# Copies of the values in four buffers instead of three, in a decoder layer on one Trainium2 core

## The chip, the cores and the metric

The kernel runs on one core of one Trainium2 chip. Its time is the device time of one launch in microseconds (us). Before the change three launches took 1444.77, 1449.1 and 1452.68 us, so the median is 1449.1 us. Nothing is split over cores: all engines named below belong to this one core. PE is the matrix engine (TensorE), DVE the vector engine, ACT the scalar engine, POOL is GpSimd, and SP is the engine that here does nothing but issue DMAs.

## The reference, cut to what matters

One decoder layer on x of 4 x 512 x 512 in float32: a recurrent attention with a state for each head, a cross attention on 64 context rows for each batch element, and a feed forward network with quantised weights and a Walsh-Hadamard transform. The change touches the recurrence. There are 32 heads, 8 key rows and 16 value columns for each head.

```python
x = x + attn(_layernorm(x)); x = x + xattn(_layernorm(x), ctx_512); x = x + ffn(_layernorm(x))

def step(S, inp):                       # inside attn, over the 512 time steps
    rt, kt, vt, dt = inp
    kv = kt[..., :, None] * vt[..., None, :]
    ot = jnp.einsum('bhk,bhkv->bhv', rt, S + bonus[None, :, :, None] * kv)
    return (S * dt[..., :, None] + kv, ot)

def h_bitlinear(x, w):                  # inside ffn: its input is transformed first
    return jnp.einsum('bsh,oh->bso', act_quant(fwht(x)), weight_quant(w))
```

## The kernel before, in words

The 512 time steps of each batch element are cut in two chunks of 256 steps (`C`), so there are eight chunks, n = 0 to 7. A chunk goes through a front (layer norm, token mixing, the projections r, w, k, v and g), the scan (the recurrence and its output projection), a cross attention and the feed forward network (together the back). The work is skewed over turns. In one turn (`turn(scan, back, ahead)`, called by `steps`) three chunks are in hand: the scan of chunk n, the back of chunk n - 1, and the front of chunk n + 1, which also does the first two scan units of chunk n + 1. Each engine runs its own list of turns. The turns with the scans of chunks 1 to 6 stand in a loop whose body holds two of them, the odd chunk first; so the work on an odd chunk's scan begins just behind the start of a loop pass. The scan of chunk 0 goes with the preparation of the weights, that of chunk 7 with the last turn but one.

The scan of one chunk has eight units, u = 0 to 7. For each unit the same four things happen:

- SP issues four DMAs (`repeat_values`, L371) that copy rows of `vT` eight times over the partitions into a buffer named by `vrep(n, u)`. This is a unit's copy.
- POOL multiplies the buffer in place by the keys (`f_products`, L1757).
- DVE runs four scans over the buffer (`f_states`, L1410) and multiplies the states by r (`f_outputs`, L1426), and where the chunk is even it puts the last states by (L1430).
- PE sums over the key rows (`f_reduce`, L594, eight matmuls for a unit).

`vrep` has three buffers: units 0, 3 and 6 use the place `XQ` (in chunk 0 the place `SL`), units 1, 4 and 7 use `mix[0]`, units 2 and 5 use `mix[1]`. The two `mix` buffers also hold the mixed inputs of the projections: that of r is in `mix[0]`, that of g, the last one, in `mix[1]`. Hence the waits in SP's list: the copy of unit 0 waits until v is read out, that of unit 1 until the projection r is done, that of unit 2 until the second half of the projection g (the last gate) is done, and each later copy until the scan of the unit three before it is done (`scanned`). SP's list is in program order, and one turn of it is: copies of units 4 to 7, the load of x, the load of the keys of the cross attention (L350), copies of units 0 to 3 of the next chunk, and then the store of the finished chunk (L422), which waits until DVE has added the feed forward output (`k_out`, L1556).

Around the scan the other engines are interleaved by hand with the cross attention of chunk n - 1. PE takes the four score products (`k_scores`, L436 with `gv`) between the reductions of the units. DVE takes their maxima (L1469), one after each of the units 2 to 5, and then the reciprocals of the sums (`k_sums`, L1475), the first ahead of unit 6 and the second ahead of unit 7. POOL's list is: products of units 1 to 5, the bonus (L1762), products of units 6 and 7, then `k_attn(k, 0)` (L1777), the bonus, `k_attn(k, 1)`. PE's next steps are the transposes of the attention weights (L661), which wait for `k_attn`, then the reduction of unit 6, the first four heads' pairs of the attention output (L674), the reduction of unit 7, the second transposes, and the rest of L674.

`HT` is the place of `hT`, which holds the transposed units of the Hadamard transform in the feed forward network. `k_hadamard` fills it twice for each chunk (ACT, L1081), and its last reader is the product that PE puts into the bank of ("y", 1, 3). While the weights are being quantised (the turn ahead of the loop) the raw weights lie over the same place; `wq_done` counts the nine quantised pieces (`quantize`, L1299).

Of the kernel before, what the change touches and what calls it, by code (L numbers as in the profile page):

```python
# [90 lines left out]
def decoder_layer(nc, x, ctx_t, ctx_roll, pack, pairs, ffn, out):  # L91
    COL, PACK_W = packing()
    ctx = ExitStack()
    with ctx:
# [111 lines left out]


        def vrep(n, u):

            if u % 3:  # L210
                return mix[u % 3 - 1]
            at = SL if isinstance(n, int) and n == 0 else XQ
            return area(at, 1024).rearrange("p (c t) -> p c t", c=4)

        VREP_USES = [3, 3, 2]

        class Stat:
            def __init__(self, at):
# [55 lines left out]
        def read_out(phase, step, *name):  # L274
# [5 lines left out]
                 "x_in0", "x_in1", "g_in0", "g_in1", "v_in0", "v_in1", "y_out0", "y_out1",  # L280
                 "zeroed", "quant", "kv1_done", "kv_done", "prep", "asum_done", "wm_done", "wq_done", "gn2_done", "wv_sum", "wv_mean", "wv_centred",
                 "stats_f", "aggr_f", "std_f", "rstd_f", "nmr_f", "xn_f", "stats_b", "aggr_b", "std_b", "rstd_b", "nmr_b", "xn_b",
                 "edge", "kept", "delta_done", "xz_done", "mixed", "mixed_k", "gtanh", "rkb_done", "vrep_in0", "vrep_in1", "vrep_in2",
                 "kv_ready", "s0_set", "scanned", "rs_ready", "carried",
                 "red_part", "bt_done", "sq_done", "rsd_done", "gna_done",
                 "og_done", "mx_done", "rc_done", "attn_done", "small", "qm_done", "xq_done",
# [22 lines left out]
        def _(sp):  # L309
# [40 lines left out]
                    sp.dma_start(gv[:, k, :, :], gd[b, 4 * k:4 * k + 4, :, :].rearrange("h p n -> p h n")  # L350
                                 ).then_inc(s[f"g_in{k}"], 16)

            def repeat_values(n, units, after=None):
                for u in units:
                    m, vg = u // 4, u % 4
                    if u == 0:

                        if after is not None:
                            sp.wait_ge(*after)
                        sp.wait_ge(*read_out("front", n, "v", 1))  # L360
                    elif u == 1:

                        sp.wait_ge(*filled("front", n, "r"))
                    elif u == 2:

                        sp.wait_ge(*filled("front", n, "g", 1))
                    else:
                        sp.wait_ge(s["scanned"], 7 * n + u - 2)
                    for vv in (0, 2, 1, 3):
                        row = 32 * vv + vg % 2  # L370
                        sp.dma_start(vrep(n, u)[:, vv, :],  # L371
                                     vT[row:row + 31:2, 2 * m + vg // 2, :].unsqueeze(1).to_broadcast([16, HK, C])
                                     ).then_inc(s[f"vrep_in{u % 3}"], 16)

            def load_v(n, b, k):

# [3 lines left out]
            def turn(scan, back, ahead):  # L380
                n, k = number(scan), number(back)
                cross_now = scan and back
                cross_last = scan and not ahead
                quantize_now = scan and not back
                if scan:
                    repeat_values(n, range(4, 6))
                if quantize_now:
                    load_x(*ahead)
                    ship(4)
                if scan:  # L390
                    repeat_values(n, range(6, 8))
                if quantize_now:
                    ship(5)
                    ship(6)
                    sp.wait_ge(s["scanned"], 7)
                    load_matrix(0, range(1, 3))
                    ship(7)
                if ahead and back:
                    sp.wait_ge(*read_out("front", k, "wo", 1))
                    load_x(*ahead)  # L400
                if scan and not back:
                    load_matrix(1, range(3))
                    load_matrix(2, range(3))
                    for u in range(2):
                        sp.wait_ge(s[f"v_out{u}"], 64 * (NPAIR // 2))
                        sp.wait_ge(s[f"g_out{u}"], 16 * (NPAIR // 2))
                    load_g(0)
                if cross_now:
                    sp.wait_ge(*filled("back", k, "xo", 1))
                    load_g(scan[0])  # L410
                if cross_last:
                    for half in range(2):
                        load_v(n, scan[0], half)
                if not scan and not back:
                    for pair in range(4):
                        ship(pair)
                if ahead:
                    repeat_values(number(ahead), range(0, 4), (s["asum_done"], 24) if quantize_now else None)
                if back:
                    b, h = back  # L420
                    sp.wait_ge(*read_out("back", k, "dn", 1))
                    sp.dma_start(out[b, C * h:C * h + C, :].rearrange("(i p) n -> p i n", p=P), xs[:, h, :, :]  # L422
                                 ).then_inc(s[f"y_out{h}"], 16)
# [1306 lines left out]
        def _(gp):  # L1730
# [19 lines left out]
            def f_products(n, units):  # L1750
                for u in units:
                    m = u // 4
                    if u == 0:
                        gp.wait_ge(*read_out("front", n, "k"))
                    gp.wait_ge(s[f"vrep_in{u % 3}"], 64 * VREP_USES[u % 3] * n + 64 * (u // 3 + 1))
                    kv = vrep(n, u)
                    g.tensor_tensor(kv, kv, kT[:, m, :].unsqueeze(1).to_broadcast([P, 4, C]), ALU.mult  # L1757
                                    ).then_inc(s["kv_ready"], 1)
# [171 lines left out]
```

## Time and profile before

| | |
|---|---|
| launches, median | 1449.1 us (1444.77 to 1452.68) |
| profiled execution | 1451.74 us, span 1449.9 us |
| mean granted clock of TensorE | 0.885 of full speed |
| PE busy | 1127.7 us, 78% |
| DVE busy | 887.4 us, 61% |
| ACT busy | 548.8 us, 38% |
| POOL busy | 319.8 us, 22% |
| DMA | 126.70 MB, mean 87 GB/s |
| chain that ended last | PE 41%, DVE 21%, issue 11%, DMA 8%, ACT 8%, SP 6%, POOL 5% |

No engine is busy all the time, and the shares are means over stages that differ. The chain that ended last goes back and forth between PE and DVE, with short stretches on the copies: DMA work<-work has 4% of it and the POOL product L1757 has 3%. So the busy shares don't tell what one copy is worth. That has to be read in the stage in which the copies are waited for.

### The profile page before, as it was taken

To read this page: it belongs to the slowest core of one execution; us is meant where nothing else is said; L and a number is where in the kernel's file an instruction comes from. 1 tells how busy PE (TensorE), PEld (TensorE's weight loads), DVE (VectorE), ACT (ScalarE), POOL (GpSimd) and SP (SyncE) were. 2 spreads that over 40 slices of the span, in tenths; PEclk is the share of its full clock that TensorE was granted. 3 is DMA by queue.
4 is the path that set the end of the run, shared out by engine and by line. 5 is a ranking of instruction groups with operands and counts; after the bars stand their busy time and mean duration, and the time that the engine had idled before them with its cause. 6 is when DMAs were issued, how large, how long until landed. Compare 5 with 4: busy or idle time off the path is not lost.

```text
span 1449.9 us, 15383 instructions
## 1 busy us (share of the span) xinstructions
PE 1127.7 (78%) x5014; PEld 659.7 (45%) x5014; DVE 887.4 (61%) x1424; ACT 548.8 (38%) x1240; POOL 319.8 (22%) x200
## 2 busy tenths in 40 slices
PE   6992846147577998897989898979898899878665
PEld 3561423035234744573457345734573466335343
DVE  3440932166967686677567847774778576755353
ACT  2110112334242634363435344434444354454432
POOL 1011210003422142124212512151225213401000
PEclk9896876669789999899999999989999989999787
DMA  7444453336320062016101610251025104220000
GB/s 295 160 154 153 118 180 131 109 116 213 94 89 26 16 160 88 1 30 176 59 1 30 174 59 0 46 160 59 1 57 148 59 1 102 88 87 29 15 1 15
DMA packets 63609, 126.70 MB, mean 87 GB/s; under 512 B 5408, under 2 KB 38432, under 8 KB 59040
## 3 DMA queue, kind: packets, MB, share of 16 engines
q1 hardware_dynamic: 61504, 110.92, 24.8%
q10 hardware_dynamic: 2016, 14.68, 3.1%
q8 instruction: 46, 0.75, 0.2%
q14 instruction: 43, 0.35, 0.1%
HBM read 71.05 MB, written 20.97 MB: 63 GB/s over the span
## 4 chain that ended last, share of the span: by engine, by line
PE 41%; DVE 21%; issue 11%; DMA 8%; ACT 8%; SPq 6%; POOL 5%; DVEq 0%; ACTq 0%; POOLq 0%
PE bank L436 17%; PE bank L674 8%; DMA work<-work 4%; PE bank L720 4%; DMA wf<-in_pairs 3%; POOL work L1757 3%; SPq L339 3%; DVE work L1534 3%; DVE work L1410 3%; DVE work L1533 2%; PE bank L534 2%; ACT work L931 2%; SPq L371 2%; DVE work L1365 2%; DMA work<-in_ffn 2%
## 5 line engine op out<-in xcount | busy, mean ns | idle before, releaser
L436 PE MATMUL bank<-work,wp 128*128 128x256 f32 (+2 forms) x960 | 239.5, 407 | 28.9 <-DVE work L1365 14.6
L1410 DVE TENSOR_TENSOR_SCAN work<-bank,work 128x256 f32<-128x256 f32 x256 | 171.3, 733 | 85.5 <-POOL work L1757 80.8
L436 PEld LDWEIGHTS bank<-work,wp 128*128 128x128 f32 (+2 forms) x960 | 180.0, 192 | 82.7 <-issue 43.1
L1757 POOL TENSOR_TENSOR work<-work 128x1024 f32<-128x1024 f32 x64 | 153.1, 2397 | 261.9 <-DMA work<-work 261.9
L436 PE MATMUL bank<-wf,work 128*128 128x512 bf16 (+1 forms) x800 | 196.3, 400 | 11.9 <-issue 4.5
L1748 POOL TENSOR_TENSOR work<-work 128x512 f32<-128x512 f32 x64 | 75.5, 1200 | 400.0 <-DVE work L1365 400.0
L436 PEld LDWEIGHTS bank<-wf,work 128*128 128x128 bf16 (+1 forms) x800 | 81.6, 105 | 120.1 <-issue 26.1
L674 PE MATMUL bank<-gv,work 128*128 128x512 f32 x256 | 121.8, 621 | 0.0
L436 PE MATMUL bank<-gv,work 128*128 128x512 f32 x256 | 117.6, 603 | 1.1 <-ACT work L1028 0.8
L1037 ACT ACTIVATE work<-bank,st 128x64 f32<-128x64 f32 x256 | 76.4, 329 | 99.3 <-DVE st L1469 99.3
L594 PE MATMUL bank<-work,wp 128*32 128x256 f32 x512 | 45.8, 437 | 73.9 <-DVE work L1381 54.7
L1540 DVE TENSOR_REDUCE st<-work 128x1 f32<-128x2048 f32 x16 | 36.6, 2286 | 81.2 <-ACT work L1087 81.2
L1534 DVE TENSOR_TENSOR work<-work 128x1024 f32<-128x1024 f32 x64 | 84.9, 1327 | 0.0
L720 PE MATMUL bank<-wp,work 128*128 128x128 f32 x512 | 73.3, 294 | 13.8 <-ACT work L1081 13.8
L1533 DVE TENSOR_TENSOR work<-work 128x1024 f32<-128x1024 f32 x64 | 82.9, 1295 | 1.3
L534 PE MATMUL bank<-zx,wp 32*128 32x256 f32 x320 | 69.5, 417 | 16.9 <-DVE work L1365 12.9
L1426 DVE TENSOR_TENSOR work<-work,bank 128x1024 f32<-128x1024 f32 x64 | 78.0, 1219 | 1.7
L674 PEld LDWEIGHTS bank<-gv,work 128*128 128x128 f32 x256 | 48.6, 200 | 60.1 <-issue 60.1
L720 PEld LDWEIGHTS bank<-wp,work 128*128 128x128 f32 x512 | 66.6, 203 | 19.3 <-ACT work L1081 15.6
L1519 DVE TENSOR_TENSOR work<-work,bank 128x512 f32<-128x512 f32 x64 | 41.8, 682 | 52.9 <-ACT work L1072 41.4
L436 PEld LDWEIGHTS bank<-gv,work 128*128 128x128 f32 x256 | 46.2, 189 | 59.5 <-issue 59.3
L436 PE MATMUL bank<-wp,work 128*128 128x512 f32 x128 | 60.0, 623 | 10.4 <-POOL work L1771 10.4
(143 smaller groups left out, 1550.9 us busy)
## 6 DMA issues: line engine op xcount, KB each, us to landing
work<-work SPq DMA_DIRECT2D x256, 128.0 KB, 2.5
gv<-g_scratch SPq DMA_DIRECT2D x16, 1024.0 KB, 7.5
wf<-in_pairs SPq DMA_DIRECT2D x8, 1792.0 KB, 17.6
gv<-v_scratch ACTq DMA_DIRECT2D x14, 1024.0 KB, 5.3
v_scratch<-wf SPq DMA_DIRECT2D x32, 256.0 KB
g_scratch<-gv SPq DMA_DIRECT2D x8, 1024.0 KB, 16.5
work<-in_ffn SPq DMA_DIRECT2D x6, 1088.0 KB, 5.1
work<-in_ffn SPq DMA_DIRECT2D x3, 1920.0 KB, 6.9
```

Source lines behind the costliest of these rows:

```text
L436: last = mm(dst, l, r, start=(n == 0), stop=(n == len(pairs_) - 1), **kw)
L534: last = mm(job.bank[:, C * a:C * a + C], wx2[r:r + RLO, k // 4, (2 * j + a) * P:(2 * j + a) * P + P], zx[r:r + RLO, k, :], start=True, st ...
L594: last = mm(ps[32 * vv:32 * vv + 32, C * (vg // 2):C * (vg // 2) + C], selw[:, 32 * e:32 * e + 32], state[u % 2][:, vv, 0:C], start=(e == ...
L674: last = mm(job.bank[:], cross(n).aT[i][:, h, :], gv[:, h // 4, h % 4, :], start=(h == 0), stop=(h == 7))
L720: last = mm(ps[:, a * P:a * P + P], hT[:, j % 2, a * P:a * P + P], had, start=True, stop=True)
L1037: last = f(cross(n).et[i][:, XL * head:XL * head + XL], job.bank[:, XL * h:XL * h + XL], ACT.Exp, bias=mx[:, q, h:h + 1], accum_out=sm[:, ...
L1410: last = v.tensor_tensor_scan(S[:, vv, 1:C + 1], decay.bank[:, C * m:C * m + C], vrep(n, u)[:, vv, :], S[:, vv, 0:1], ALU.mult, ALU.add)
L1426: v.tensor_tensor(S[:, :, 0:C], S[:, :, 0:C], r.bank[:, C * m:C * m + C].unsqueeze(1).to_broadcast([P, 4, C]), ALU.mult).then_inc(s["rs_re ...
L1533: v.tensor_tensor(dst[:, :, 0, :], src[:, :, 0, :], src[:, :, 1, :], ALU.add)
L1534: v.tensor_tensor(dst[:, :, 1, :], src[:, :, 0, :], src[:, :, 1, :], ALU.subtract).then_inc(s["bfly"], 1)
L1748: g.tensor_tensor(a, a, xT[:, 2 * j:2 * j + 2, 1:C + 1], ALU.add).then_inc(s["mixed"], 1)
L1757: g.tensor_tensor(kv, kv, kT[:, m, :].unsqueeze(1).to_broadcast([P, 4, C]), ALU.mult).then_inc(s["kv_ready"], 1)
```

## The change

`vrep` gets a fourth buffer and goes round by u % 4: units 0 and 4 in `XQ` (chunk 0: `SL`), units 1 and 5 in `mix[0]`, units 2 and 6 in `HT` (chunk 0: the second half of `xs`), units 3 and 7 in `mix[1]`. The waits of SP follow:

- unit 2 waits for the last reader of `hT` in the back of this turn; chunk 1 has no such back yet and waits for the nine quantised pieces; chunk 0 has no wait of its own,
- unit 3 now has the wait for the last gate,
- units 4 to 7 wait for the scan of the unit four before them instead of three.

```diff
         def vrep(n, u):
-            if u % 3:
-                return mix[u % 3 - 1]
-            at = SL if isinstance(n, int) and n == 0 else XQ
-            return area(at, 1024).rearrange("p (c t) -> p c t", c=4)
-
-        VREP_USES = [3, 3, 2]
+            first = isinstance(n, int) and n == 0
+            if u % 4 == 2 and first:
+                flat = xs[:, 1, :, :].rearrange("p i n -> p (i n)")
+            else:
+                flat = area({0: SL if first else XQ, 1: MIX, 2: HT, 3: MIX + 1024}[u % 4], 1024)
+            return flat.rearrange("p (c t) -> p c t", c=4)
...
-            def repeat_values(n, units, after=None):
+            def repeat_values(n, units, after=None, back=None):
...
                     elif u == 2:
-
+                        if back is not None:
+                            sp.wait_ge(*filled("back", back, "y", 1, 3))
+                        elif n == 1:
+                            sp.wait_ge(s["wq_done"], 9)
+                    elif u == 3:
                         sp.wait_ge(*filled("front", n, "g", 1))
                     else:
-                        sp.wait_ge(s["scanned"], 7 * n + u - 2)
+                        sp.wait_ge(s["scanned"], 7 * n + u - 3)
...
-                    repeat_values(number(ahead), range(0, 4), (s["asum_done"], 24) if quantize_now else None)
+                    repeat_values(number(ahead), range(0, 4), (s["asum_done"], 24) if quantize_now else None, k)
...
-                    gp.wait_ge(s[f"vrep_in{u % 3}"], 64 * VREP_USES[u % 3] * n + 64 * (u // 3 + 1))
+                    gp.wait_ge(s[f"vrep_in{u % 4}"], 128 * n + 64 * (u // 4 + 1))
```

No instruction of PE, DVE, ACT or POOL changes its place. On SP the copies keep their order too; what moves is the wait at the head of each. SP's list in the loop, copies of units 0 to 3 of the next chunk, then the store of the finished chunk and the copy of unit 4; bank_full2 is the projection r, bank_full0 the last gate, scanned the scans. Before:

```order
L371 DMA work<-work 128x1x256 [waits bank_freed3]
L371 DMA work<-work 128x1x256 x3
L363 ISA
L371 DMA work<-work 128x1x256 [waits bank_full2]
L371 DMA work<-work 128x1x256 x3
L366 REGISTER_ALU
L371 DMA work<-work 128x1x256 [waits bank_full0]
L371 DMA work<-work 128x1x256 x3
L368 ISA
L371 DMA work<-work 128x1x256 [waits scanned]
L371 DMA work<-work 128x1x256 x3
```

The same place after the change; bank_full7 is the bank of ("y", 1, 3):

```order
L374 DMA work<-work 128x1x256 [waits bank_freed3]
L374 DMA work<-work 128x1x256 x3
L362 ISA
L374 DMA work<-work 128x1x256 [waits bank_full2]
L374 DMA work<-work 128x1x256 x3
L365 REGISTER_ALU
L374 DMA work<-work 128x1x256 [waits bank_full7]
L374 DMA work<-work 128x1x256 x3
L369 REGISTER_ALU
L374 DMA work<-work 128x1x256 [waits bank_full0]
L374 DMA work<-work 128x1x256 x3
```

The last gate's wait has moved from the third copy to the fourth. The other place is SP's list just ahead of the loop, the copies of units 0 to 3 of chunk 1. Before:

```order
L371 DMA work<-work 128x1x256 [waits bank_freed3,asum_done]
L371 DMA work<-work 128x1x256 x3
L371 DMA work<-work 128x1x256 [waits bank_full2]
L371 DMA work<-work 128x1x256 x3
L371 DMA work<-work 128x1x256 [waits bank_full0]
L371 DMA work<-work 128x1x256 x3
L371 DMA work<-work 128x1x256 [waits scanned]
L371 DMA work<-work 128x1x256 x3
```

After:

```order
L374 DMA work<-work 128x1x256 [waits bank_freed3,asum_done]
L374 DMA work<-work 128x1x256 x3
L374 DMA work<-work 128x1x256 [waits bank_full2]
L374 DMA work<-work 128x1x256 x3
L374 DMA work<-work 128x1x256 [waits wq_done]
L374 DMA work<-work 128x1x256 x3
L374 DMA work<-work 128x1x256 [waits bank_full0]
L374 DMA work<-work 128x1x256 x3
```

Here the third copy, and with it all that is behind it on SP, now waits for the last quantised piece.

## Rows read from the trace of the kernel before

**Rows 1.** The page, costliest groups: out<-in xcount | busy, mean ns | idle before

```profile
L1410 DVE TENSOR_TENSOR_SCAN work<-bank,work 128x256 f32<-128x256 f32 x256 | 171.3, 733 | 85.5 <-POOL work L1757 80.8
```

**Rows 2.** Timeline of DVE, scan of chunk 4: start, us, what, [idle before <-releaser]

```profile
805.47 2.68 DVE L1410 TENSOR_TENSOR_SCAN work<-bank,work 128x256 f32<-128x256 f32 x4 [2.55 <-POOL work L1757]
...
809.39 0.68 DVE L1469 TENSOR_REDUCE st<-bank 128x8 f32<-128x512 f32 x1
...
824.17 0.24 DVE L1475 RECIPROCAL st<-st 128x16 f32<-128x16 f32 x1
...
827.25 1.22 DVE L1426 TENSOR_TENSOR work<-work,bank 128x1024 f32<-128x1024 f32 x1
...
832.08 1.22 DVE L1426 TENSOR_TENSOR work<-work,bank 128x1024 f32<-128x1024 f32 x1
```

**Rows 3.** Timeline of POOL, scan of chunk 4

```profile
803.08 2.36 POOL L1757 TENSOR_TENSOR work<-work 128x1024 f32<-128x1024 f32 x1 [6.37 <-DMA work<-work]
...
823.27 2.36 POOL L1757 TENSOR_TENSOR work<-work 128x1024 f32<-128x1024 f32 x1 [3.65 <-DMA work<-work]
825.59 1.90 POOL L1777 TENSOR_TENSOR work<-work,st 128x1024 f32<-128x1024 f32 x1
```

**Rows 4.** Timeline of SP, copies of units 1 and 2 of chunk 4

```profile
789.94 2.49 SPq L371 DMA_DIRECT2D work<-work  x4
...
798.67 2.48 SPq L371 DMA_DIRECT2D work<-work  x4
```

**Rows 5.** The line of the copies, from 797 to 801 us

```profile
DMA to landing us min/median/max: 2.4/2.4/2.5
```

**Rows 6.** Timeline of PE, scan of chunk 4

```profile
804.60 3.70 PE L436 MATMUL bank<-gv,work 128*128 128x512 f32 x8
...
823.64 0.64 PE L594 MATMUL bank<-work,wp 128*32 128x256 f32 x8 [2.18 <-DVE work L1426]
827.62 1.97 PE L661 MATMUL bank<-wp,work 128*128 128x128 f32 x8 [3.34 <-POOL work L1777]
...
830.53 5.10 PE L674 MATMUL bank<-gv,work 128*128 128x512 f32 x8
```

**Rows 7.** Waits of all engines over the whole span: total us, times, longest

```profile
PE bank L661 <- POOL work L1777: 30.5, 8, 5.6
```

**Rows 8.** Timeline of DVE, scan of chunk 5

```profile
947.11 2.68 DVE L1410 TENSOR_TENSOR_SCAN work<-bank,work 128x256 f32<-128x256 f32 x4 [2.41 <-POOL work L1757]
...
965.67 0.24 DVE L1475 RECIPROCAL st<-st 128x16 f32<-128x16 f32 x1
...
968.75 1.22 DVE L1426 TENSOR_TENSOR work<-work,bank 128x1024 f32<-128x1024 f32 x1
```

**Rows 9.** Timeline of PE, scan of chunk 5: reductions of units 6 and 7

```profile
973.54 1.08 PE L594 MATMUL bank<-work,wp 128*32 128x256 f32 x8
...
979.25 0.64 PE L594 MATMUL bank<-work,wp 128*32 128x256 f32 x8
```

**Rows 10.** Timeline of DVE, scan of chunk 3

```profile
685.15 2.68 DVE L1410 TENSOR_TENSOR_SCAN work<-bank,work 128x256 f32<-128x256 f32 x4 [1.52 <-POOL work L1757]
```

**Rows 11.** Timeline of DVE, from the last quantised pieces to the scan of chunk 1

```profile
371.20 3.38 DVE L1299 TENSOR_SCALAR wf<-work 128x2176 bf16<-128x2176 f32 x1
...
381.23 1.29 DVE L1299 TENSOR_SCALAR wf<-work 128x2176 bf16<-128x2176 f32 x1
...
383.83 2.67 DVE L1410 TENSOR_TENSOR_SCAN work<-bank,work 128x256 f32<-128x256 f32 x4
...
402.48 0.24 DVE L1475 RECIPROCAL st<-st 128x16 f32<-128x16 f32 x1
```

**Rows 12.** Timeline of POOL, chunk 1: a product and the first attention weights

```profile
371.09 2.34 POOL L1757 TENSOR_TENSOR work<-work 128x1024 f32<-128x1024 f32 x1 [2.76 <-DMA work<-work]
...
405.92 1.91 POOL L1777 TENSOR_TENSOR work<-work,st 128x1024 f32<-128x1024 f32 x1
```

**Rows 13.** Busy time by stretch: stretch, us, PE, PEld, DVE, ACT, POOL busy (instructions), PEclk, DMA

```profile
827.00:830.00 3.00, 2.38 (x16) 1.77 (x16) 2.85 (x7) 0.98 (x2) 2.94 (x3) 0.50 0.72 287
```

More of the change, by code:

```diff
@@ L282, in decoder_layer @@
                  "stats_f", "aggr_f", "std_f", "rstd_f", "nmr_f", "xn_f", "stats_b", "aggr_b", "std_b", "rstd_b", "nmr_b", "xn_b",
-                 "edge", "kept", "delta_done", "xz_done", "mixed", "mixed_k", "gtanh", "rkb_done", "vrep_in0", "vrep_in1", "vrep_in2",
+                 "edge", "kept", "delta_done", "xz_done", "mixed", "mixed_k", "gtanh", "rkb_done", "vrep_in0", "vrep_in1", "vrep_in2", "vrep_in3",
                  "kv_ready", "s0_set", "scanned", "rs_ready", "carried",
@@ L372, in repeat_values @@
                                      vT[row:row + 31:2, 2 * m + vg // 2, :].unsqueeze(1).to_broadcast([16, HK, C])
-                                     ).then_inc(s[f"vrep_in{u % 3}"], 16)
+                                     ).then_inc(s[f"vrep_in{u % 4}"], 16)
             def load_v(n, b, k):
```

## The prediction, made before the changed kernel was run

> **What bounds the kernel now.** I read the costliest groups first. In the row of the DVE scans [rows 1] the reader is to see the last part: DVE stood idle 85.5 us ahead of its scans, 80.8 us of it for POOL's product L1757. That is a wait chain of copy, product, scan. Then I looked for where it sits, in the timelines of one chunk. In the scan of chunk 4 DVE waits once only, 2.55 us ahead of unit 2 [rows 2]. POOL starts that product at 803.08 us, after waiting for the copy [rows 3]. The copy was issued from 798.67 to 801.15 us [rows 4] and landed 2.4 us later [rows 5], which is 803.0 us. SP's copy of unit 1 had been issued from 789.94 to 792.43 us [rows 4], so SP stood still for 6.2 us, waiting for the last gate. Units 3 to 7 make DVE wait nowhere in this chunk.
>
> The second thing is at the other end of the stage. PE waits 2.18 us for DVE ahead of the reduction of unit 5 and then 3.34 us for POOL ahead of the transposes L661 [rows 6]. POOL was late because its list puts the product of unit 7 (823.27 to 825.63 us, after 3.65 us of waiting for the copy) ahead of the attention weights (825.59 us), although the sums they need were ready with the reciprocal at 824.41 us [rows 2, 3]. Over the whole span this wait of PE is 30.5 us in eight times [rows 7]. So the stage ends when PE gets its attention weights and the outputs of units 6 and 7.
>
> **What the change does to one even chunk** (chunk 4, first in the second half of the loop body). The copy of unit 2 no longer waits for the gate: its new wait, the last product of the Hadamard transform, comes before the projection r in PE's list, so it is over when unit 1's copy goes. It is issued at 792.5 to 795.0, lands at 797.4, and the product is done by 799.8 us. DVE can then start unit 2 at 803.1 instead of 805.47 us, 2.4 us earlier.
>
> Not all of that goes on. DVE's next step after unit 2 is the maximum L1469, at 809.39 us, and PE's score product for it ends at 804.60 + 3.70 = 808.30 us [rows 2, 6]. PE runs at full clock there, without a wait, so it will not be earlier. DVE would come at 807.0 us and wait until 808.35 us. The DVE chain gains 809.39 - 808.35 = 1.04 us. From there on each unit with its maximum takes 4.7 us on DVE against 4.2 us on PE, and DVE leads no more.
>
> Copies of units 4 to 7 are released one unit earlier, about 4.7 us, so the product of unit 7 is done some 5 us before 825.6 us. The attention weights then wait for the reciprocal alone: 824.41 - 1.04 = 823.37, start 823.4 instead of 825.59 us. PE's L661 starts at 825.4 instead of 827.62 and takes 1.97 us as before: 827.4 us. The output of unit 6 is ready at 828.47 - 1.04 = 827.43 us. The reduction of unit 6 follows at 827.45 us, where before it followed L661 at 829.5 us. The group L674 takes 5.10 us as before, and the reduction of unit 7 starts at 833.6 instead of 835.6 us; DVE has its output at 833.30 - 1.04 = 832.3 us. Gain: 2.05 us. What comes behind it in the turn (the output projection, layer norm, quantisation, the feed forward network) hangs on this point by PE and DVE in sequence, so the gain stays.
>
> Worked in the same way at the same places, chunks 2, 6 and 7 give 1.8, 1.7 and 1.2 us; they differ in how late POOL was. The even kind sums to 6.75 us.
>
> **An odd chunk** (chunk 5). Here DVE begins unit 2 about 3 us later against PE, as the loop pass starts in between, and waits 2.41 us there [rows 8]. PE's score product is long done, so the full 2.3 us pass. The reciprocal comes at 965.91 - 2.3 = 963.6 us; the product of unit 7, which before ended at 969.6 us because its copy was issued beside a 1 MB load, is done by then. The weights are ready at 965.5, L661 ends at 967.6, the output of unit 6 is ready at 969.97 - 2.3 = 967.7 us. The reduction of unit 6 starts at 967.7 instead of 973.54 us [rows 9]: 5.8 us. That of unit 7 needs 972.5 us from DVE and 973.4 us from PE, against 979.25 us: 5.8 us. In chunk 3 DVE waits another 1.52 us ahead of unit 6 [rows 10], which goes too; the same working gives 5.7 us. Two chunks: 11.5 us.
>
> **Chunk 1, the part that costs.** Its copy of unit 2 now waits for the last quantised piece. That piece ends at 381.23 + 1.29 = 382.52 us [rows 11]. A copy (2.5 us of issue, 1.9 from the last issue to the landing) and a product (2.36) later the scan could begin at 389.4 instead of 383.83 us, 5.6 us late. But the piece itself comes earlier. The same instruction took 3.38 us at 371.20 and 1.29 us at 381.23 us [rows 11]; the slow one ran beside the product of unit 3, at 371.09 us [rows 12]. That product moves behind the wait, so 2.1 us come back and the delay of DVE is 3.5 us. Queued behind the wait on SP are the copies of units 3 to 7: unit 3's lands at about 387.4 us, its product ends at 389.8 us and its scan is due at 392, so it is in time. The delay meets slack: the reciprocal was ready at 402.72 us, the attention weights started at 405.92 us only [rows 11, 12]. They will start at 406.2 us, and the output of unit 6 adds as much. Cost at the reduction of unit 7: 0.5 us; between -0.5 (if PE also gains from the earlier pieces) and 2.6 us (if none of the 2.1 us comes back).
>
> The Trainium skill, SBUF — State Buffer, section Who interferes with whom, says that GpSimd and VectorE's two-port modes take a shared pair of ports by an exclusive lock, the second one blocking until the first has finished. The rows agree: 3.38 against 1.29 us, and the difference of 2.09 us is most of one product of 2.34 us. By a rule of no contention the sum for chunk 1 would be 2.6 instead of 0.5 us. In the loop the moved product of unit 2 falls beside the scan of unit 1, which reads one input from PSUM; there scans and products overlap today at 2.68 and 2.36 us [rows 2, 3].
>
> **Chunk 0** gains nothing: its copies land behind a transfer of pair weights in any case, and DVE meets no wait in units 2 to 5. The added waits elsewhere cost nothing, as they are over when SP comes to them; if the transform's last product came after r, at most the 6.2 us between the two copies would be lost again, which is today's state. More copies are not made: 256 as before.
>
> **The sum:** 6.75 + 11.5 - 0.5 = 17.75, say 18 us. Against the profiled execution 1451.74 - 18 = 1433.7 us. That execution lies 2.6 us above the median of the launches, 1449.1 us, within their spread of 8 us; I forecast the median, 1449.1 - 18 = 1431 us.
>
> **What the slow clock adds.** From 827 to 830 us the granted clock is 0.50 [rows 13], the lower level of 1.2 GHz, after PE had stood idle 5.5 of 6.2 us; there L674 takes 5.10 us, where the eight matmuls of L436 of the same shape take 3.70 us [rows 6]. After the change PE's idle time before it is about 3.3 us (1.1 ahead of unit 5, 2.2 ahead of L661). Which level is granted then, no row tells. The sum above keeps today's slow stretch.
>
> The Trainium skill, TensorE: Matmul & The Clock Gate, section HAM oscillation, says that waits between groups of matmuls throttle the clock again each time. The row of 0.50 agrees; what the shorter wait gives is the next rival.
>
> **Rivals.** (1) The slow stretch goes. L661 and L674 then run at 3.70 for 5.10 us, but the reduction of unit 7 can't be before DVE's output: chunk 4 gains 832.3 against 833.6, 1.3 us more, chunk 5 0.9 us, chunk 3 0.5 us, the others near nothing. With it 17.75 + 2.7 = 20.5: 1428.6 us. For it: less idle time. Against it: 3.3 us of idle time may still be enough to lose the level.
> (2) Only DVE's shift comes through, since POOL's list or a late copy still holds the attention weights. For it: the copies of units 6 and 7 run into the load of values (the 3.65 us of rows 3). Then 1.05 for each of the chunks 2, 4, 6 and 7, 2.3 for 5, 3.6 for 3, less 0.5: 9.6 us, 1439.5 us.
> (3) It does not do what it says: the product of unit 2 is still late, as something else holds the copy, and only the slack changes. No row speaks for it; 1449 us. The same time comes out if the slow clock moves into the score products, where PE is the bound: 17.75 us are used up when six chunks lose 3 us each.
> (4) The other side, slower: the slow stretch not only moves there but grows. If one of 6.8 us fell wholly on matmuls that bound the stage in each of the six chunks and one of the same length stayed where it is today, half of 6.8 us would be lost six times, 20 us, for 1451 us; at twice this length, 13.6 us, 41 us are lost, less 18: 1472 us. It decides from 3 us a chunk. Against it: shorter idle time has no reason to lengthen a slow stretch.
>
> **How the numbers follow.** Forecast 0.60 (its own range 1426 to 1437: the launches spread by 8 us, chunk 1 by 3); rival 1 0.16; rival 2 0.12; rival 3 0.09; rival 4 0.03. A change under 0.5%, 7.2 us, can't be told from none here. Faster by more are the forecast, rival 1 and rival 2 nearly wholly: 0.87. Same: 0.10. Slower: 0.03. The range 1422 to 1441 leaves out rivals 3 and 4 and a little at the fast end.
>
> **What would show it.** In the changed profile: no wait of DVE ahead of unit 2 in chunks 2 to 7, but about 1.3 us ahead of the first L1469 in the even ones, for PE L436; L1777 directly behind the first L1475; PE's wait for L1777 at some 2 us a chunk, half of the 30.5 us; in chunk 1 a wait of DVE of about 5 us for the product of unit 2, and the second L1299 at 1.3 us; six fast copies of unit 2. It would be wrong if DVE still waited for L1757 in the loop, if L1777 started well behind L1475, or if PE's score products were slower than 3.70 us.

## The result and the profile after

The changed kernel took 1439.1 us (median of four launches, 1437.03 to 1441.19) against 1449.09 us before. The ratio is 0.9929, 95% interval 0.9908 to 0.9951: about 10 us faster. Five more rounds gave 0.9934 (0.9909 to 0.9959). These 10 us may be a little too many: the medians over all launches of this study are 1447.0 us for the kernel before (74 launches) and 1440.0 us for the changed one (10), 7 us apart. The forecast was 1431 us and a gain of 18; the range held the time and the sign is right, but only about half of the gain came, or somewhat less.

The profiled execution has a span of 1435.2 us, 14.7 us less than the profiled one of before. The costliest group of DVE scans now reads as follows (page; columns as in [rows 1]; the scans of one unit now stand in a row of their own, since that unit's buffer is `xs`):

```profile
L1413 DVE TENSOR_TENSOR_SCAN work<-bank,work 128x256 f32<-128x256 f32 x248 | 165.9, 733 | 58.4 <-POOL work L1760 53.2
```

DVE in the scan of chunk 4, after (timeline; the rows that answer to [rows 2]):

```profile
795.46 2.68 DVE L1413 TENSOR_TENSOR_SCAN work<-bank,work 128x256 f32<-128x256 f32 x4
...
800.76 0.69 DVE L1472 TENSOR_REDUCE st<-bank 128x8 f32<-128x512 f32 x1 [1.30 <-PE bank L439]
...
815.63 0.24 DVE L1478 RECIPROCAL st<-st 128x16 f32<-128x16 f32 x1
```

The wait ahead of unit 2 is gone, and a new one of 1.30 us for PE's score product stands where the prediction put it. POOL in the same chunk, after (answers to [rows 3]):

```profile
790.56 2.35 POOL L1760 TENSOR_TENSOR work<-work 128x1024 f32<-128x1024 f32 x1 [1.41 <-DMA work<-work]
...
806.69 4.67 POOL L1760 TENSOR_TENSOR work<-work 128x1024 f32<-128x1024 f32 x2
815.95 1.90 POOL L1780 TENSOR_TENSOR work<-work,st 128x1024 f32<-128x1024 f32 x1 [4.59 <-DVE st L1478]
```

The product of unit 7 ends 4.6 us ahead of the attention weights, which now wait for the reciprocal alone. PE, after (answers to [rows 6]):

```profile
815.10 0.64 PE L597 MATMUL bank<-work,wp 128*32 128x256 f32 x8 [1.20 <-DVE work L1429]
817.98 1.36 PE L664 MATMUL bank<-wp,work 128*128 128x128 f32 x8 [2.24 <-POOL work L1780]
819.98 1.08 PE L597 MATMUL bank<-work,wp 128*32 128x256 f32 x8 [0.65 <-DVE work L1429]
820.99 5.92 PE L677 MATMUL bank<-gv,work 128*128 128x512 f32 x8
826.84 0.64 PE L597 MATMUL bank<-work,wp 128*32 128x256 f32 x8
```

PE is idle for 1.20 and 2.24 us, where 1.1 and 2.2 us had been computed. But the first attention products now take 5.92 us, where they took 5.10 us. Busy time by stretch for the same place (columns as in [rows 13]; the clock is the one with two decimals ahead of the last two columns):

```profile
816.00:819.00 3.00, 1.02 (x8) 0.96 (x8) 2.97 (x5) 2.55 (x17) 3.00 (x2) 0.94 0.50 120
819.00:822.00 3.00, 2.35 (x11) 0.70 (x10) 2.89 (x7) 0.86 (x2) 1.84 (x2) 0.50 0.57 235
822.00:825.00 3.00, 3.00 (x5) 1.35 (x4) 2.79 (x5) 0.00 (x0) 0.14 (x1) 0.50 0.00 0
825.00:828.00 3.00, 3.00 (x17) 1.17 (x16) 0.39 (x1) 0.00 (x0) 0.00 (x0) 0.92 0.00 0
```

The clock has fallen to 0.50, the lower level of 1.2 GHz, and by the means of these stretches it is back at about 825.5 us. So some 4.5 of the group's 5.92 us lie on the lower level. In the trace of before the clock was back at about 833.4 us, and some 2.8 of the group's 5.10 us lay on it:

```profile
832.00:834.00 2.00, 2.00 (x4) 0.79 (x3) 1.34 (x3) 0.00 (x0) 0.00 (x0) 0.66 0.00 0
834.00:836.00 2.00, 2.00 (x12) 0.54 (x10) 0.00 (x0) 0.00 (x0) 0.00 (x0) 1.00 0.00 0
```

### The profile page after: what moved, and what is told of

Its sections match the earlier page's. It is cut to its first block, busy times and chain, and to the rows that moved or that the text cites. A ratio compares the mean times of both kernels' runs of the same rounds, so it can differ in the third digit from the quotient of the medians.

```text
span 1435.2 us, 15333 instructions
## 1 busy us (share of the span) xinstructions
PE 1127.3 (79%) x4982; PEld 660.5 (46%) x5014; DVE 885.5 (62%) x1424; ACT 548.3 (38%) x1240; POOL 319.7 (22%) x200
## 4 chain that ended last, share of the span: by engine, by line
PE 43%; DVE 23%; ACT 8%; issue 8%; DMA 8%; SPq 6%; POOL 3%; DVEq 0%; ACTq 0%; POOLq 0%
PE bank L439 19%; PE bank L677 8%; DMA wf<-in_pairs 4%; PE bank L723 4%; DVE work L1413 3%; SPq L338 3%; DVE work L1537 3%; DVE work L1536 2%; ACT work L934 2%; DMA work<-in_ffn 2%; PE bank L537 2%; DVE work L1368 2%; PE bank L597 2%; PE bank L714 2%; ACT work L945 1%
## 5 line engine op out<-in xcount | busy, mean ns | idle before, releaser
L439 PE MATMUL bank<-wf,work 128*128 128x512 bf16 (+1 forms) x768 | 189.9, 401 | 16.4 <-issue 6.6
L1413 DVE TENSOR_TENSOR_SCAN work<-bank,work 128x256 f32<-128x256 f32 x248 | 165.9, 733 | 58.4 <-POOL work L1760 53.2
L1760 POOL TENSOR_TENSOR work<-work 128x1024 f32<-128x1024 f32 x62 | 148.4, 2399 | 176.1 <-DMA work<-work 176.1
L537 PE MATMUL bank<-zx,wp 32*128 32x256 f32 x320 | 73.5, 438 | 16.9 <-DVE work L1368 12.9
L537 PEld LDWEIGHTS bank<-zx,wp 32*128 32x128 f32 x320 | 50.8, 208 | 36.2 <-DVE work L1368 16.4
```

The source lines that it names most:

```text
L439: last = mm(dst, l, r, start=(n == 0), stop=(n == len(pairs_) - 1), **kw)
L537: last = mm(job.bank[:, C * a:C * a + C], wx2[r:r + RLO, k // 4, (2 * j + a) * P:(2 * j + a) * P + P], zx[r:r + RLO, k, :], start=True, st ...
L1413: last = v.tensor_tensor_scan(S[:, vv, 1:C + 1], decay.bank[:, C * m:C * m + C], vrep(n, u)[:, vv, :], S[:, vv, 0:1], ALU.mult, ALU.add)
```

## Where the time went: two traces of each kernel

One pair of traces says 14.7 us and the medians say 10, so each kernel was profiled twice.

again: the changed kernel once more, no edit.

> The changed kernel once more, for the size of its gain and for a second trace. The trace already seen is 14.7 us shorter than that of before, the medians of four launches differ by 10.0 us. Theory A (the gain is in the scan stages and is the same in every launch; the rest is spread between launches): the median gain is 10 to 15 us, and in the trace the stretches from the reduction of unit 7 of one chunk to that of unit 0 of the next are as long as before, about 105.5 us, while the even chunks 4, 6 and 7 gain 1 to 2 us at the reduction of unit 6 but only 0.2 to 1.2 us at that of unit 7, since the first group of attention products runs 0.8 to 1.0 us longer at the lower clock. Theory B (the difference between the medians is a cost outside the scan stages): some stretch between the scan stages is longer by several us in this trace too.

Measured: 1440.66 us, ratio 0.9934 (0.9909 to 0.9959), span 1439.0 us. The stretches between the scan stages are as long as before, as theory A says, but its gain of 10 to 15 us is met by neither measure: the ratio stands for 9.6 us, and the medians of these rounds (1446.99 and 1440.66 us) differ by 6.3 us.

b_again: the kernel before once more, no edit.

> The kernel before, unchanged, for a second trace of it. The first trace is an execution of 1451.74 us, while the median of its launches is 1447 to 1449 us; against it the changed kernel gained 14.7 us in the traces and 10 in the medians. Theory A (the start of the kernel, up to the first reduction of chunk 1, and the place of PE's slow stretch differ from launch to launch): this trace is 1446 to 1450 us, the part from that reduction to the reduction of unit 6 in each chunk is as in the first trace within 0.5 us, and what differs is the part before 378.7 us and the stretches from unit 6 to unit 7. Theory B (the first trace is typical and the medians of the changed kernel hide a cost): the same 1449.9 us of span again, part by part.

Measured: 1446.51 us, ratio to its own other launches 1.0005 (0.9984 to 1.0025), span 1444.9 us. Theory A's time is met, but not its 0.5 us for the stretch from unit 0 to unit 6: in chunks 1, 3 and 5 this trace is 2.5 to 2.9 us shorter there. Theory B is not met either.

The table is worked out from the starts of PE's reductions in the four timelines. Chunk 1 is counted from its first copy's issue (the table's first row); "to unit 6" runs from the reduction of unit 0 to that of unit 6.

| us | before, 1st | before, 2nd | changed, 1st | changed, 2nd |
|---|---|---|---|---|
| up to chunk 1's first copy | 354.2 | 355.0 | 355.3 | 356.6 |
| chunk 1, first copy to unit 6 | 55.7 | 53.1 | 56.0 | 56.1 |
| even kind (2, 4, 6, 7), to unit 6 | 108.3 | 108.5 | 101.8 | 101.8 |
| odd chunks 3 and 5, to unit 6 | 64.8 | 59.4 | 52.8 | 52.7 |
| unit 6 to unit 7, chunks 1 to 7 | 37.4 | 38.5 | 38.8 | 41.2 |
| unit 7 to next unit 0, six times | 632.9 | 632.7 | 632.8 | 632.7 |
| chunk 7's unit 7 to the end | 196.7 | 197.8 | 197.7 | 197.8 |
| span | 1449.9 | 1444.9 | 1435.2 | 1439.0 |

Three things follow. The stretches between the scan stages are the same, so nothing was paid there. The changed kernel is steady up to unit 6, and the kernel before is not: its odd chunks differ by 5.4 us and its chunk 1 by 2.6 us. A third trace with the copies of before, b_warm below, has 60.4 and 53.7 us there, so the first trace, from which the prediction was made, looks like the unusual one. And the stretch from unit 6 to unit 7 and the tail vary as well; the experiments below show that they depend on the clock.

The difference in the odd chunks can be read in POOL's rows of chunk 3. First trace of before (the product of unit 6 and that of unit 7 are one merged row):

```profile
682.76 4.65 POOL L1757 TENSOR_TENSOR work<-work 128x1024 f32<-128x1024 f32 x2 [7.25 <-DMA work<-work]
687.36 1.91 POOL L1777 TENSOR_TENSOR work<-work,st 128x1024 f32<-128x1024 f32 x1
```

Second trace of before:

```profile
674.84 2.36 POOL L1757 TENSOR_TENSOR work<-work 128x1024 f32<-128x1024 f32 x1 [1.11 <-DMA work<-work]
680.30 2.35 POOL L1757 TENSOR_TENSOR work<-work 128x1024 f32<-128x1024 f32 x1 [3.10 <-DMA work<-work]
682.62 1.90 POOL L1777 TENSOR_TENSOR work<-work,st 128x1024 f32<-128x1024 f32 x1
```

In the first the copy of unit 6 landed 8.0 us after its last issue, in the second 1.8 us after. The line of the copies, from 670 to 676 us, in the first trace and then the second, tells the same from single DMAs:

```profile
DMA to landing us min/median/max: 2.4/2.6/8.6
```

```profile
DMA to landing us min/median/max: 2.4/2.4/3.6
```

In both a 1 MB load of values is issued from ACT just behind it, at 675.01 and at 673.24 us. The load itself landed 7.9 us after its issue in the first trace and 5.5 us in the second. The load behind it is not enough for a slow landing: in chunks 1 to 6 of the two traces the copy of unit 6 has the load some 0.3 us behind its last issue twelve times, and it landed after 1.8 us nine times and after 3.2, 8.0 and 3.3 us in chunks 1, 3 and 5 of the first trace. What makes the landing slow in one execution and not in the other these traces don't show.

In the changed kernel the copies of units 6 and 7 are issued before the load, and in chunks 2 to 7 of its two traces they land within 1.9 us. Late landings are not ruled out by this, but they no longer matter: in the trace of warm (below) the copy of unit 7 landed 5.4 us after its last issue in chunk 3, and the attention weights still waited for the reciprocal alone.

## Experiments on the parts of the change

**u2_only.** The changed kernel with the old release of the late copies:

```diff
-                        sp.wait_ge(s["scanned"], 7 * n + u - 3)
+                        sp.wait_ge(s["scanned"], 7 * n + u - 2)
```

> The changed kernel, but units 4 to 7 are copied only when the scan of the unit three before is done, as in the kernel before; unit 2 is still copied without the last gate. Theory A (two separate gains: DVE starts unit 2 earlier, and the attention weights no longer stand behind unit 7's product): DVE has no wait ahead of unit 2, but POOL's attention weights again start 1 us or more behind the first reciprocal. Gain against the kernel before 3 to 8 us: 1.0 us in each of chunks 2, 4, 6 and 7, some 2.3 us in 5 and 2 to 3.6 us in 3, less some 3.5 us in chunk 1, where the copy of unit 7 is then late by all of DVE's delay. Theory B (the first gain is all): the time is that of the changed kernel, 10 to 15 us below before.

Measured: 1444.44 us, ratio 0.997 (0.995 to 0.999): some 4 us of gain by the ratio, 2.5 us between the medians of these rounds. POOL in chunk 4:

```profile
823.38 2.34 POOL L1760 TENSOR_TENSOR work<-work 128x1024 f32<-128x1024 f32 x1 [4.34 <-DMA work<-work]
825.68 1.91 POOL L1780 TENSOR_TENSOR work<-work,st 128x1024 f32<-128x1024 f32 x1
```

The product of unit 7 holds the attention weights again, as theory A says. Alone, the earlier start of unit 2 brings less than half of the gain.

**copies_only.** The late copies stay early, and unit 2 waits for the gate again:

```diff
-                        if back is not None:
-                            sp.wait_ge(*filled("back", back, "y", 1, 3))
-                        elif n == 1:
+                        if isinstance(n, int) and n == 1:
                             sp.wait_ge(s["wq_done"], 9)
+                        sp.wait_ge(*filled("front", n, "g", 1))
```

> The changed kernel, but the copy of unit 2 waits for the last gate again (in chunk 1 for the last quantised piece as well); the four buffers and the earlier copies of units 4 to 7 stay. Theory A: DVE waits 2.4 to 2.5 us ahead of unit 2 as before, and POOL's attention weights start directly behind the first reciprocal. The gain at the reduction of unit 6 is 1.0 us in chunk 4, 0.9 or less in 2, 6 and 7, 3.5 us in 5 and 3.8 us in 3; less about 1 us in chunk 1: 6 to 9 us in all. Theory B (the gain is unit 2's start alone): within 2 us of the kernel before.

Measured: 1443.67 us, ratio 0.9966 (0.9949 to 0.9982): 5 us by the ratio and 3.3 us between the medians, under the 6 to 9 expected, which had been counted from the first trace of before. DVE waits ahead of unit 2 again, and the attention weights follow the reciprocal. DVE and POOL in chunk 4:

```profile
802.46 2.68 DVE L1412 TENSOR_TENSOR_SCAN work<-bank,work 128x256 f32<-128x256 f32 x4 [2.52 <-POOL work L1759]
...
821.48 1.90 POOL L1779 TENSOR_TENSOR work<-work,st 128x1024 f32<-128x1024 f32 x1 [4.47 <-DVE st L1477]
```

Each half alone gives a little under half: 4.3 and 4.9 of 9.6 us by the ratios, 2.5 and 3.3 of 6.3 us by the medians of the same rounds. The gain has the two sources that were named.

**wq7.** The wait of chunk 1 cut to the piece that lies over the buffer:

```diff
-                            sp.wait_ge(s["wq_done"], 9)
+                            sp.wait_ge(s["wq_done"], 7)
```

> The changed kernel, but the copy of unit 2 of chunk 1 waits for the seventh quantised piece instead of the ninth; it is the piece whose raw weights lie over the place of the copy. Theory A (chunk 1's wait costs the changed kernel 1 to 2.5 us, since DVE stands 5.6 us ahead of unit 2 and part of that is covered): the product of unit 2 ends before DVE comes to unit 2, no wait there; the product of unit 3 falls beside a quantised piece again, which takes 3.4 us instead of 1.3; the reduction of unit 7 of chunk 1 comes 1.5 to 2.5 us earlier against the start of the chunk's scan stage, and the time is 1 to 2.5 us below the changed kernel. Rival B (the wait is covered wholly by what PE and POOL wait for anyway): no difference beyond 0.5 us in the trace.

Measured: 1440.69 us, ratio 0.9942 (0.9919 to 0.9965), no different from the changed kernel. The wait ahead of unit 2, which in the changed kernel is this row, is gone:

```profile
388.40 2.68 DVE L1413 TENSOR_TENSOR_SCAN work<-bank,work 128x256 f32<-128x256 f32 x4 [5.62 <-POOL work L1760]
```

Chunk 1's stretch from unit 0 to unit 6 fell from 33.5 to 28.1 us. But unit 0 came at 383.5 instead of 377.8 us. DVE's row for the same quantised piece, in the changed kernel and then in this one:

```profile
372.35 1.29 DVE L1302 TENSOR_SCALAR wf<-work 128x2176 bf16<-128x2176 f32 x1
```

```profile
369.39 3.23 DVE L1298 TENSOR_SCALAR work<-work,st 128x2176 f32<-128x2176 f32 x1
372.66 3.31 DVE L1300 TENSOR_SCALAR work<-work 128x2176 f32<-128x2176 f32 x1
376.01 3.31 DVE L1302 TENSOR_SCALAR wf<-work 128x2176 bf16<-128x2176 f32 x1
```

All three instructions of the piece now run beside the products of units 2 and 3 and take 2 us more each (3.23, 3.31 and 3.31 us, against 1.34, 1.29 and 1.29 us in the changed kernel). What the earlier copy wins, the products take from DVE. Theory A's gain of 1 to 2.5 us did not come: it had counted one slow instruction and there are three. (This trace's span, 1433.8 us, is low, with 38.3 us from unit 6 to unit 7 over the seven chunks and a tail of 196.6 us; the median says otherwise.)

## Experiments on the clock and on PE's order

**warm.** The changed kernel with matmuls in PE's idle time. They write into the bank of the first transposes, which overwrite them:

```diff
+            def keep_busy(n, count):
+                job = use("back", n, "at", 0, 0)
+                pe.wait_ge(job.freed, job.before)
+                for c in range(count):
+                    mm(job.bank[:], ident, wv[:, c, :], start=True, stop=True)
...
+                if i == 0:
+                    keep_busy(n, 4)
                 pe.wait_ge(s["attn_done"], CT * n + i + 1)
...
-                    f_reduce(n, range(4, 6))
+                    f_reduce(n, range(4, 5))
+                if cross_now:
+                    keep_busy(k, 2)
+                if scan:
+                    f_reduce(n, range(5, 6))
```

> The changed kernel with six more matmuls of 128 rows by 512 columns for each chunk on PE, whose results are overwritten: two ahead of the reduction of unit 5 and four ahead of the transposes of the attention weights, where PE stands idle for 1.1 and 2.2 us. Theory A (the idle time brings PE to the lower clock, and the slow stretch costs 1 to 2 us in the group of attention products of most chunks and 1 us behind chunk 7): the granted clock stays at 1.0 through the scan stage, the time from the reduction of unit 6 to that of unit 7 is 4.8 us in all of chunks 2 to 7 (5.0 to 7.0 in the changed kernel's traces), and the time is 5 to 8 us below the changed kernel, near 1433 us. Rival B (the clock falls for what PE does before or after as well): the slow stretch stays or moves, no difference beyond 2 us. Rival C (the added matmuls make PE late): the reduction of unit 6 comes later by up to 0.5 us for each chunk and the kernel is up to 3 us slower than the changed one.

Measured: 1430.96 us, ratio 0.9881 (0.9857 to 0.9905), 8 to 10 us below the two medians of the changed kernel. Busy time by stretch, and the first attention products, chunk 4:

```profile
816.00:826.00 10.00, 10.00 (x52) 4.53 (x45) 8.85 (x16) 3.30 (x18) 4.97 (x3) 1.00 0.31 105
```

```profile
821.39 3.70 PE L686 MATMUL bank<-gv,work 128*128 128x512 f32 x8
```

The clock stays at 1.00, the upper level of 2.4 GHz, and the group takes 3.70 instead of 5.92 us. From unit 6 to unit 7 there are 4.2 to 4.6 us in every chunk, and the tail is 195.5 instead of 197.7 us. So it was the idle time ahead that brought the lower level, and rival B falls. Rival C's cost is there as well: the reduction of unit 6 comes 0.85 us later in the even chunks, because the four matmuls take 3.71 us.

**b_warm.** The same matmuls in the kernel before.

> The kernel before with the same added matmuls on PE (two ahead of the reduction of unit 5, four ahead of the transposes of the attention weights), whose results are overwritten. Theory A (the change's gain with the clock held up is the whole of what was forecast, and the lower clock took part of it back): the scan stages keep the full clock, the time from the reduction of unit 6 to that of unit 7 is 4.8 us or less in every chunk, the stretch to the reduction of unit 6 stays 26.5 to 32.5 us, since DVE and POOL set it; the kernel is 3 to 8 us faster than before, 1440 to 1444 us, and the changed kernel with the same matmuls (1431.0 us) is 10 to 15 us below it. Rival B (the added matmuls bring the whole gain and the change nothing): within 3 us of 1431 us. Rival C: PE's longer idle times of up to 5.7 us still bring the lower clock, and the time is as before.

Measured: 1437.53 us, ratio 0.993 (0.9915 to 0.9945). The added matmuls alone give 10 us, more than the 3 to 8 expected, and at least as much as the change alone. With them in both kernels the change brings 6.6 us (1437.5 to 1431.0). Theory A's 10 to 15 us are not met: they had been counted from the first trace of before. Rival B is not met either, since 6.6 us remain.

**warm_small.** The changed kernel with half as many added matmuls (the edit is against warm):

```diff
-                    keep_busy(n, 4)
+                    keep_busy(n, 2)
...
-                    keep_busy(k, 2)
+                    keep_busy(k, 1)
```

> The changed kernel with half as many added matmuls: one ahead of the reduction of unit 5 and two ahead of the transposes. Each of them took two records of 0.46 us in the trace of the fuller version, so that its four took 3.7 us where 2.2 us were idle, and the reduction of unit 6 came 0.85 us later in each chunk. Theory A (half is enough to hold the clock): full clock in the scan stages, 25.5 us to the reduction of unit 6 and 4.8 us from there to unit 7, bound by DVE: 30.3 us instead of 30.6, within 2 us of 1431 us. Rival B (the rest of the idle time brings the lower clock back): 5 us or more from unit 6 to unit 7 in most chunks, and 1435 to 1440 us.

Measured: 1430.28 us, ratio 0.9887 (0.9871 to 0.9904). Theory A holds from chunk 2 on: 25.5 us to unit 6 and 4.8 us from there to unit 7 in chunks 2, 4 and 6, with DVE as the bound:

```profile
823.38 0.64 PE L597 MATMUL bank<-work,wp 128*32 128x256 f32 x8 [0.56 <-DVE work L1442]
```

In chunk 1 the matmuls left are too few. PE still waits 3.00 us there, and the granted clock from 406 to 410 us is 0.57:

```profile
405.34 0.64 PE L597 MATMUL bank<-work,wp 128*32 128x256 f32 x8 [3.00 <-DVE work L1442]
```

This is the best version by its median, 17 us below the kernel before, but not told apart from warm.

**warm_small7.** The last with the wait for the seventh piece.

> The same as the last, and the copy of unit 2 of chunk 1 waits for the seventh quantised piece instead of the ninth. Theory A (what chunk 1 wins in its scan stage, the quantisation ahead of it loses to the products of units 2 and 3 that then run beside it): the scan stage of chunk 1 is 3 to 5 us shorter than in the last kernel, the stretch from chunk 0's unit 7 to chunk 1's unit 0 2 to 6 us longer, and the time is the same within 2 us. Rival B: only the first of the two holds, and it is 3 us or more faster.

Measured: 1430.4 us, ratio 0.988 (0.9863 to 0.9897), the same, as theory A says. Chunk 1 took 28.1 instead of 33.7 us to unit 6, and the stretch ahead of it 170.5 instead of 166.3 us.

**max_late.** The first maximum moved behind unit 3 on DVE:

```diff
-                if cross_now:
-                    k_scores(k, 0, 0)
                 if scan:
                     f_scan(n, b, h, range(3, 4))
...
                 if cross_now:
+                    k_scores(k, 0, 0)
                     k_scores(k, 1, 0)
```

> The changed kernel, but DVE takes the maximum of the first scores behind unit 3 instead of behind unit 2, together with the second. Theory A (the term that cut the gain of the even chunks is PE's score product, for which DVE waits 1.3 us in chunks 2, 4, 6 and 7): that wait is gone, DVE then waits 0.3 to 0.6 us for the second score product, and the reduction of unit 6 comes 0.6 to 0.8 us earlier in these four chunks and as before in 3 and 5; in all 2.5 to 3 us. Rival B (the exponentials of ACT, which now start a unit later, hold the attention weights or the load of values): the first reciprocal is as before, but POOL starts the attention weights later than 0.1 us behind it or PE waits for the values ahead of its attention products; no gain or a loss up to 4 us.

Measured: 1438.24 us, ratio 0.9939 (0.9921 to 0.9957), the changed kernel's time, and the reduction of unit 6 came 0.6 us later in the even chunks instead of earlier. Neither theory had the reason. DVE in chunk 4:

```profile
802.02 0.15 DVE L1433 TENSOR_REDUCE carry<-work 128x4 f32<-128x4 f32 x1
804.20 0.06 DVE L1405 MEMSET work<- 128x4 f32 x1 [2.02 <-PE bank L597]
```

Unit 3 writes over the states of unit 1, so it waits for PE's reduction of unit 1, and in PE's order that stands behind the first score product, for which the maximum had waited. The wait of 1.30 us covered a second one for the same group of PE. **warm_late** puts both edits together.

> Both of the last two edits on the changed kernel: the added matmuls and the later maximum. Theory A: the gains add up, since one shortens the time to the reduction of unit 6 and the other the time from there to unit 7: 7 to 11 us below the changed kernel, 1430 us or a little more. Rival B (with the idle time of PE another 0.7 us shorter the clock stays up anyway, so that the added matmuls only cost): not faster than the faster one of the two alone.

Measured: 1434.22 us, ratio 0.9905 (0.9881 to 0.9929), slower than warm alone by 3 us, as rival B's "not faster than the faster one alone". Its reason is another, at least in part: DVE's loss of max_late stays, and the stretch from unit 6 to unit 7 is 31.8 instead of 30.4 us over the seven chunks. In chunk 4 PE waits for DVE again ahead of the reduction of unit 7, 0.32 us. Of the 3.5 us between the two spans another 1.7 us lie ahead of chunk 1's first copy; why is not shown.

## Why the prediction was right or wrong, step by step

- **Start of unit 2.** Right: the wait ahead of it is gone in chunks 2 to 7.
- **Even kind, 6.75 us.** Right at the reduction of unit 6: 108.3 or 108.5 to 101.8 us, 6.5 to 6.7 us. The forecast, though, gives these 6.75 us at the reduction of unit 7, and there the four chunks gained 4.0 us in the means of the traces; the rest went in the slow stretch (below). The term that cut the gain of DVE from 2.4 to 1.04 us, PE's score product, shows as the wait of 1.30 us.
- **The attention weights behind the reciprocal alone.** Right; PE waits for them 18.0 us in the span where it had waited 30.5 us [rows 7], so more than the half that was forecast is left. The second trace of before has 23.1 us.
- **Odd chunks, 11.5 us. This step is mis-sized, and it is the largest miss.** Against the first trace 12.0 us came up to unit 6, near the 11.5 worked out; against the second, 6.7 us; in the means of the traces, 9.3 us. The rows of chunk 5 and the 1.52 us [rows 8 to 10] held late landings. The prediction named the load of values beside them, but took their size, a chance event of one execution, for the kernel's own.
- **Chunk 1, 0.5 us.** Against the first trace it cost 0.3 us, against the second 3.0 us. The slack that was to cover the delay (402.72 to 405.92 us, [rows 11, 12]) was again a late landing, that of unit 7's copy, 4.4 us after its last issue; in the second trace the copy took 1.9 us and the slack is 0.65 us. The wait of 5 us on DVE (5.62) and the piece at 1.29 us came as forecast.
- **"The group L674 takes 5.10 us as before." Wrong.** The slow stretch did not stay in place: from unit 6 to unit 7 the changed kernel takes 38.8 and 41.2 us over seven chunks, the kernel before 37.4 and 38.5. That is 2 us in the mean, and it took back what rival 1 had hoped for. 3.4 us of idle time (1.20 and 2.24) were still enough to bring the lower level, and in chunk 4 it then falls on more matmuls.
- **Chunk 0, nothing.** Open: the first copy of chunk 1 came 1.4 us later in the two traces of the changed kernel than in those of before, in the mean. In 13 traces of this study it comes from 353.4 to 356.8 us; three of them are of the kernel before (353.4 to 355.0) and ten of changed ones (354.2 to 356.8). Whether the change does this was not tested.

The sum in means of two traces: 6.6 and 9.3 us from the even and the odd chunks, less 1.6 in chunk 1, less 2.1 from unit 6 to unit 7, less 0.5 in the tail and 1.4 ahead of chunk 1, which is 10.3 us; the spans' means differ by 10.3 us and the medians of the first launches by 10.0. Against the 17.75 us of the forecast, the odd chunks lack 2.2 us, the stretch from unit 6 to unit 7 takes 2.1, the start 1.4, chunk 1 another 1.1 and the tail 0.5. So rival 2's time was the nearest one, but its mechanism (POOL's list still holding the weights) was not what happened. The forecast's own range, 1426 to 1437 us, missed the median of 1439.1 us; the stated range of 1422 to 1441 us held it since it took in rival 2's time, and that is luck, as rival 2 did not occur.

The forecast left open which level of the clock is granted after 3.3 us of idle time: it was the lower one again (0.50), and in warm, with the waits filled, the clock stays at 1.00. The Trainium skill, TensorE: Matmul & The Clock Gate, section HAM oscillation, describes a kernel in which a wait between groups of matmuls throttles the clock each time. The traces of the changed kernel agree (0.50 in chunk 4), and so does warm from the other side.

## What to carry to other kernels

Read a wait that ends with a transfer in two executions before its size goes into a sum: two executions of the kernel before differ by 7.8 us in the stages up to unit 6, mostly by how late its copies landed, and a change that issues them earlier gains in the median only what a usual execution loses there. When a change shortens the idle time ahead of a group of matmuls without closing it, take the group at the lower clock over its whole length for one bound of its time; filling the idle time with matmuls that are thrown away was worth at least as much here as the change. Where DVE waits for a PE group, look which other wait hangs on the same group, since moving the first only shows the second.

## What the runs showed of the hardware that was not expected

The same copy of 512 KB in four DMAs landed 1.8 or 8.0 us after its last issue in two executions of one kernel, with a load of 1 MB issued from ACT 0.3 us behind it in both (the last issue ended at 674.69 us and the load was issued at 675.01 us, then 672.93 and 673.24 us). And throwaway matmuls made both kernels faster: 1437.5 for 1446.5 to 1449 us, and 1430.3 for 1439 to 1441 us, at a mean granted clock of 0.898 to 0.904 instead of 0.885 to 0.891.
